# Mixture-of-experts results added as whole tiles in a row of six, and up-weights loaded ahead of down-weights

## The chip, the cores and the metric

One Trainium2 chip, one core of it. The metric is the device time of one launch of the kernel in microseconds (us).

## What is computed

4 x 1024 tokens of 256 channels pass through a chain of layers: a half-weighted feed-forward, an attention over sets of tokens, the half feed-forward again, then a mixture-of-experts layer, a linear attention, and the mixture-of-experts layer once more. Everything is float32 outside; the two mixture layers are what the change is about. Cut to that layer:

```python
probs = softmax(gelu([xf, stats(xf)] @ r1_w.T + r1_b) @ r2_w.T)
topp, topi = top_k(probs, 2)
score = where(routed, probs, -inf)
idx = argsort(-score, axis=0)[:cap].T        # 32 experts, the best 160 tokens of each
w = take_along_axis(Wc.T, idx, 1) * valid
up = einsum('eci,eji->ecj', xf[idx], w_up)    # 256 -> 2 x 512
gate, upv = split(up, 2)
ye = einsum('ecj,eoj->eco', silu(gate) * upv, w_down)
out = zeros((T, C)).at[idx.reshape(-1)].add((w[..., None] * ye).reshape(-1, C))
...
out = out + einsum('tg,tgo->to', gw, ay)      # 16 adapters, one for each pair of experts
x = x + 0.5 * out
```

A token is in the lists of at most two experts, once as its first choice and once as its second.

## The kernel before

The stages run one after the other on the one core, with a barrier between them; each mixture layer has a router stage and then a stage of its own made by `dispatch`, which first runs the programs of `route` (choosing) and then those of `experts` (computing). `dispatch` stands twice in the program: the first one adds into the DRAM tensor `x_sum`, which the next stage reads back, the second one into `out`, the kernel's output. Before each, the router has stored the tokens' residual there, so the experts' results are only added.

**Tiling.** Experts are taken in quads of four (`EQ`). An expert has 160 slots; a quad's 640 slots are five tiles (`ST_TILES`) of 128 rows: tiles 0 to 3 hold the first 128 slots of one expert each, tile 4 holds the last 32 slots of all four. `TWO` groups them as (0, 1), (2, 3), (4). There are eight quads; two quads make a turn, and there are four turns. Turns 0 and 1 are written out, because the second half of the experts is still being chosen beside them (the steps of `with_steps`), turns 2 and 3 are a hardware loop.

**TensorE's order** is the list `ORDER`, the same for all engines: transposes of the gathered rows (`x`), up-projection of an expert in five pairs (`up`: four of the expert, the fifth of its adapter), down-projection (`down`), transposes of a quad's results (`y`). The up-projection of expert n+1 stands ahead of the down-projection of expert n. The results of the first quad of a turn are turned and weighed between the up-pairs of the sixth expert; of the second quad, tiles 0 and 1 after the first up-pair of the eighth expert and the rest at the end of the turn. `up` waits at its first pair for both weights of its expert (`w_in[k]`, L2237) and for its adapter (`a_in`).

**Weights.** There are four buffers for experts' weights and two for adapters'. SyncE (`sync`, L2147 on) waits until the down-projection of expert n is through and then issues the up-weights (L1308) and down-weights (L1309) of expert n+4 into the same buffers, and after every second expert the adapter's two parts (L1313, L1314) that its pair n+4, n+5 of the other quad needs.

**GpSimd (POOL)** issues the indirect DMAs, all through one queue, in the order of a loop over quads: gather of quad q+2 (five, L1302), then `add(q)`. For quad 4 the gather waits for the second half's lists (`slots_made`). An add is an indirect DMA that adds 128 rows of 256 floats to the rows that its indices name (L2195). Since an accumulating DMA reads and then writes, two additions to one row must not be under way at once. Before, each tile is added twice, first with the indices of the slots that are their token's first choice, then with those that are its second; slots that don't belong to a phase go to spare rows behind the 4096 tokens. Within a phase no row occurs twice. POOL waits at the start of `add(q)` for all DMAs of quad q-1 and between the phases for all DMAs of the phase before. Only the last quad adds its tiles 0 and 1 whole (`whole`, all slots at once) and one after the other, and its other three in two phases.

**The index lists** are made on VectorE by `lists` (L1464 on) once for each half of the experts: `gather_i`, `scatter_i` and, for the second half only, `whole`.

```python
pool.wait_ge(y_out[1 - q], 16 * ST_TILES * 2 * ((quad - 1) // 2 + 1))
pool.sem_inc(y_free[1 - q], 1)
```

These two lines open `add` for every quad but the first: the buffer of the quad before is handed back to ScalarE when its DMAs have landed.

Of the kernel before, what the change touches and what calls it, by code (L numbers as in the profile page):

```python
# [17 lines left out]
ALU = mybir.AluOpType  # L18
# [7 lines left out]
P = 128  # L26
# [1126 lines left out]
EXPERTS, INTER, GROUPS_A, A_INTER = 32, 512, 16, 128  # L1153
# [6 lines left out]
EQ = 4  # L1160
# [12 lines left out]
ROUNDS = len(HIGH) + len(LOW)  # L1173
TWO = [(0, 1), (2, 3), (4,)]
ALONE = TWO[0]
SIDE, HOTS = 4, 8


# [85 lines left out]
class Moe:  # L1264
# [3 lines left out]
    def __init__(self, nc, s, name, up_dram, down_dram, aup_dram, adown_dram, out=None):  # L1268
        self.st = st = Stage(nc, name)
        self.drams = up_dram, down_dram, aup_dram, adown_dram  # L1270
        self.w_up = [st.sb(f"w_up{k}", [P, CC, 2 * INTER]) for k in range(EQ)]
        self.w_down = [st.sb(f"w_down{k}", [P, INTER // P, C]) for k in range(EQ)]
        self.a_up = [st.sb(f"a_up{k}", [P, CC, 2 * A_INTER]) for k in range(EQ // 2)]
        self.a_down = [st.sb(f"a_down{k}", [P, C]) for k in range(EQ // 2)]
        self.prob = st.sb("prob", [P, TILES, EXPERTS])
        self.of_pick = st.sb("of_pick", [P, QUADS_E, ST_TILES, 2])
        self.gather_i = st.sb("gather_i", [P, SLOT_TILES], I32)
        self.scatter_i = st.sb("scatter_i", [P, QUADS_E * 2 * ST_TILES], I32)
        self.w_in = [st.sem(f"w_in{k}") for k in range(EQ)]
        self.a_in = [st.sem(f"a_in{k}") for k in range(EQ // 2)]  # L1280
        self.x_kept = st.sem("x_kept")
        self.total = s.x_sum if out is None else out
# [20 lines left out]
                                        bass.IndirectOffsetOnAxis(ap=self.gather_i[:, at:at + 1], axis=0),  # L1303
                                        bounds_check=TOKENS - 1, oob_is_err=True).then_inc(self.x_in[q][i], 16)

    def load_expert(self, sp, e, k):
        up_dram, down_dram = self.drams[0:2]
        sp.dma_start(self.w_up[k][:], up_dram[bass.ds(e, 1)].rearrange("o p c j -> (o p) c j")).then_inc(self.w_in[k], 16)  # L1308
        sp.dma_start(self.w_down[k][:], down_dram[bass.ds(e, 1)].rearrange("o p c j -> (o p) c j")).then_inc(self.w_in[k], 16)  # L1309

    def load_adapter(self, sp, g, k):
        aup_dram, adown_dram = self.drams[2:4]
# [4 lines left out]
class Choice:  # L1317
# [146 lines left out]
    def lists(self, v):  # L1464
        nc, s, m, chain = self.nc, self.s, self.m, self.chain
        of_pick = m.of_pick[:, self.quads * self.half:self.quads * (self.half + 1)]
        gather_i = m.gather_i[:, self.tiles * self.half:self.tiles * (self.half + 1)]
        scatter_i = m.scatter_i[:, 2 * self.tiles * self.half:2 * self.tiles * (self.half + 1)]
        held, token, added, spare = self.held, self.token, self.added, self.spare
        v.wait_ge(self.listed, 1)  # L1470
        by_quad = held[:].rearrange("p n (q k) -> p n q k", k=ST_TILES)
        width = VALUES * HALF
        main = s.ps[:, self.bank, 0:width].rearrange("p (n q k) -> p n q k", n=VALUES, k=EQ)
        tail = s.ps[0:CAP - P, self.bank, width:2 * width].rearrange("p (n q k) -> p n q k", n=VALUES, k=EQ)
        nc.vector.tensor_copy(by_quad[:, :, :, 0:EQ], main)
        for k in range(EQ):
            ins = nc.vector.tensor_copy(by_quad[(CAP - P) * k:(CAP - P) * (k + 1), :, :, EQ], tail[:, :, :, k])
        chain.link(ins)
        of_quad = token[:].rearrange("p (q k) -> p q k", k=ST_TILES)
        first, second = of_pick[:, :, :, 0], of_pick[:, :, :, 1]  # L1480
        chain.link(nc.vector.scalar_tensor_tensor(out=token[:], in0=held[:, 0], scalar=float(P), in1=held[:, 1],
                                                  op0=ALU.mult, op1=ALU.add))
        chain.link(nc.vector.tensor_scalar(second, of_quad, float(TOKENS), None, ALU.is_gt))
        chain.link(nc.vector.scalar_tensor_tensor(out=of_quad, in0=second, scalar=-float(TOKENS), in1=of_quad,
                                                  op0=ALU.mult, op1=ALU.add))
        nc.vector.tensor_scalar(gather_i, token[:], -1.0, 0.0, ALU.add, ALU.max).then_inc(self.rows_known, 1)
        nc.vector.tensor_scalar(first, second, -1.0, 1.0, ALU.mult, ALU.add)
        chain.link(nc.vector.tensor_tensor(added[:, :, 1], of_quad, second, ALU.mult))
        chain.link(nc.vector.tensor_tensor(added[:, :, 0], of_quad, added[:, :, 1], ALU.subtract))
        if self.half:  # L1490
            spare_no = s.spare_no[:].rearrange("p (o k) -> p o k", o=1).broadcast_to([P, self.quads, ST_TILES])
            chain.link(nc.vector.scalar_tensor_tensor(out=self.of_any[:], in0=of_quad, scalar=0.0, in1=spare_no,
                                                      op0=ALU.is_equal, op1=ALU.mult))
            nc.vector.scalar_tensor_tensor(out=self.whole[:], in0=of_quad, scalar=-1.0, in1=self.of_any[:],
                                           op0=ALU.add, op1=ALU.add)
        spare_no = s.spare_no[:].rearrange("p (o k) -> p o k", o=1).broadcast_to([P, 2 * self.quads, ST_TILES])
        chain.link(nc.vector.scalar_tensor_tensor(
            out=spare[:].rearrange("p q i k -> p (q i) k"), in0=added[:].rearrange("p q i k -> p (q i) k"), scalar=0.0,
            in1=spare_no, op0=ALU.is_equal, op1=ALU.mult))
        nc.vector.scalar_tensor_tensor(  # L1500
            out=scatter_i, in0=added[:].rearrange("p q i k -> p (q i k)"), scalar=-1.0,
            in1=spare[:].rearrange("p q i k -> p (q i k)"), op0=ALU.add, op1=ALU.add).then_inc(self.slots_made, 1)
# [434 lines left out]
def route(nc, s, st, m, room):  # L1937
# [15 lines left out]

    def sync(sp):
        for k in range(EQ):
            m.load_expert(sp, k, k)
            if k % 2 == 0:
                m.load_adapter(sp, k // 2, k // 2)
        sp.wait_ge(shared, 1)
        sp.dma_start(share_view, share[:]).then_inc(shares_out, 16)  # L1960
        sp.wait_ge(shares_out, 16)
# [112 lines left out]
def experts(nc, s, st, m, y):  # L2074
# [2 lines left out]


    sb, sem = st.sb, st.sem
    w_up, w_down, a_up, a_down, w_in, a_in = m.w_up, m.w_down, m.a_up, m.a_down, m.w_in, m.a_in  # L2080
    of_pick, scatter_i, total, x_kept, xg, x_in = m.of_pick, m.scatter_i, m.total, m.x_kept, m.xg, m.x_in
    QE = EQ * CAP
    TURNS = EXPERTS // (2 * EQ)
# [63 lines left out]
    def sync(sp):  # L2147
# [2 lines left out]
            sp.sem_inc(y_free[q], 1)  # L2150

        def turn(t, last):
            down = [u_down[n].after(t) if isinstance(t, int) else sp.to_reg(u_down[n].after(t)) for n in range(2 * EQ)]
            for n in range(2 * EQ):
                if not (last and n >= EQ):

                    sp.wait_ge(full[u_down[n].bank], down[n])
                    m.load_expert(sp, t * 2 * EQ + n + EQ, n % EQ)
                    if n % 2:
                        m.load_adapter(sp, t * EQ + n // 2 + EQ // 2, n % EQ // 2)  # L2160

# [6 lines left out]
    def gpsimd(pool):  # L2168
# [8 lines left out]
        def add(quad):  # L2177
# [2 lines left out]
            q, t = quad % 2, quad // 2  # L2180
            first, second = ([scatter_i[:, (quad * 2 + i) * ST_TILES + k:(quad * 2 + i) * ST_TILES + k + 1]
                              for k in range(ST_TILES)] for i in range(2))
            phases = [list(enumerate(first)), list(enumerate(second))]
            if quad == QUADS_E - 1:
                phases = [[(k, late.whole[:, late.quads - 1, k:k + 1])] for k in ALONE] + [of[len(ALONE):] for of in phases]
            if quad > 0:
                pool.wait_ge(y_out[1 - q], 16 * ST_TILES * 2 * ((quad - 1) // 2 + 1))
                pool.sem_inc(y_free[1 - q], 1)
            done = 2 * ST_TILES * t
            for phase in phases:  # L2190
                if done > 2 * ST_TILES * t:
                    pool.wait_ge(y_out[q], 16 * done)
                for k, rows in phase:
                    pool.wait_ge(taken[u_y[q, k // 2].bank], u_y[q, k // 2].after(t))
# [1 line left out]
                                                 y[:, q, k, :], None, bounds_check=TOKENS + SPARE - 1, oob_is_err=True,  # L2196
                                                 compute_op=ALU.add).then_inc(y_out[q], 16)
                    done += 1

        gather(1)  # L2200
        late.lows(pool)
        pool.wait_ge(x_kept, 16 * GROUPS)
        for quad in range(QUADS_E):
            if quad + 2 == QUADS_E // 2:
                pool.wait_ge(late.slots_made, 1)
            if quad + 2 < QUADS_E:
                gather(quad + 2)
            add(quad)
        for q in range(2):
            pool.wait_ge(y_out[q], 16 * (ST_TILES * 2 * TURNS - q * len(ALONE)))  # L2210

    def tensor(pe):
        def turn_x(t, q):
# [20 lines left out]
        def up(t, n, i):  # L2234
            q, k = n // EQ, n % EQ
            if i == 0:
                pe.wait_ge(w_in[k], 64 * t + 32 * q + 32)  # L2237
                pe.wait_ge(a_in[k // 2], 64 * t + 32 * q + 32)
                if k == 0:
                    for j in range(len(TWO)):  # L2240
# [12 lines left out]

        def down(t, n):
            k, u = n % EQ, u_down[n]
            pe.wait_ge(taken[u.bank], u.before(t))
            for o in range(CC):
                for i in range(PAIRS):
# [635 lines left out]
```

## Time and profile before

| | us |
|---|---|
| median of 3 runs | 1873.26 |
| lowest, highest | 1869.15, 1877.28 |
| the profiled execution, its own time | 1868.12 |
| its span in the trace | 1866.3 |

The profile is of one execution. Its span goes from the first instruction to the last; 1.8 us of the execution's own time lie around it. The expert work of the first dispatch lies between about 849 and 1178 us of the span, that of the second between about 1528 us and the end. Engines: PE is TensorE (PEld its weight loads, which overlap), DVE VectorE, ACT ScalarE, POOL GpSimd, SP SyncE. A line number is that of the kernel's text. Indirect DMAs show on POOL with the time in which POOL issued them, not with the transfer's.

### The profile page before, as it was taken

To read this page: it belongs to the slowest core of one execution; us is meant where nothing else is said; L and a number is where in the kernel's file an instruction comes from. 1 tells how busy PE (TensorE), PEld (TensorE's weight loads), DVE (VectorE), ACT (ScalarE), POOL (GpSimd) and SP (SyncE) were. 2 spreads that over 40 slices of the span, in tenths; PEclk is the share of its full clock that TensorE was granted. 3 is DMA by queue.
4 is the path that set the end of the run, shared out by engine and by line. 5 is a ranking of instruction groups with operands and counts; after the bars stand their busy time and mean duration, and the time that the engine had idled before them with its cause. 6 is when DMAs were issued, how large, how long until landed. Compare 5 with 4: busy or idle time off the path is not lost. (4 is left out here: it accounts for less than half of the span.)

```text
span 1866.3 us, 26972 instructions
## 1 busy us (share of the span) xinstructions
PE 1513.1 (81%) x9510; PEld 1155.0 (62%) x9510; DVE 955.5 (51%) x2606; ACT 713.5 (38%) x1741; POOL 564.8 (30%) x459
## 2 busy tenths in 40 slices
PE   1789979999999578448999998389994549998994
PEld 1656644555554455338988998255552539888994
DVE  5666577788874396774441111356555754521120
ACT  0122217666667276324523232014333425322331
POOL 2443130000000342203536464322111231636445
PEclk9889989999999898558999999699996559999997
DMA  3013373324210032304869895400113125969774
GB/s 99 17 74 110 119 130 76 78 50 92 49 38 2 1 102 80 152 6 124 247 180 248 229 251 110 132 30 27 46 46 139 51 42 182 234 214 242 226 221 47
DMA packets 113488, 212.06 MB, mean 114 GB/s; under 512 B 20085, under 2 KB 79386, under 8 KB 104154
## 3 DMA queue, kind: packets, MB, share of 16 engines
q1 hardware_dynamic: 87066, 178.93, 30.1%
q0 software_dynamic: 26304, 31.60, 11.0%
q8 instruction: 68, 1.11, 0.2%
q14 instruction: 50, 0.41, 0.1%
HBM read 158.71 MB, written 51.38 MB: 113 GB/s over the span
## 5 line engine op out<-in xcount | busy, mean ns | idle before, releaser
L910 DVE TENSOR_REDUCE attnm_top<-psum 128x1 f32<-128x384 f32 (+3 forms) x384 | 212.8, 597 | 57.4 <-PE psum L995 53.3
L1132 ACT ACTIVATE attnm_prob<-psum 128x512 f32<-128x512 f32 (+1 forms) x384 | 192.1, 530 | 89.7 <-PE psum L1005 83.1
L2250 PE MATMUL psum<-moe2e_xgT,moe_w_up 128*128 128x160 f32 x1024 | 154.2, 306 | 8.2 <-issue 6.2
L2195 POOL DMA_INDIRECT out<-moe2e_y,moe_scatter_i x76 | 118.9, 1565 | 136.6 <-ACT moe2e_y L2328 82.1
L2195 POOL DMA_INDIRECT x_sum<-moe1e_y,moe_scatter_i x76 | 119.5, 1573 | 132.1 <-ACT moe1e_y L2328 70.1
L2373 DVE SCALAR_TENSOR_TENSOR moe2e_h<-moe2e_gate,psum 128x160 f32<-128x160 f32 x160 | 50.4, 321 | 211.4 <-ACT moe2e_gate L2302 170.5
L2250 PE MATMUL psum<-moe1e_xgT,moe_w_up 128*128 128x160 f32 x1024 | 153.0, 305 | 5.4 <-issue 4.1
L2373 DVE SCALAR_TENSOR_TENSOR moe1e_h<-moe1e_gate,psum 128x160 f32<-128x160 f32 x160 | 50.5, 321 | 207.0 <-ACT moe1e_gate L2302 173.1
L2250 PEld LDWEIGHTS psum<-moe2e_xgT,moe_w_up 128*128 128x128 f32 x1024 | 145.7, 195 | 11.0 <-issue 11.0
L2250 PEld LDWEIGHTS psum<-moe1e_xgT,moe_w_up 128*128 128x128 f32 x1024 | 144.3, 193 | 8.4 <-issue 8.3
L1302 POOL DMA_INDIRECT moe_xg<-xn_rows,moe_gather_i x80 | 84.2, 1053 | 172.1 <-issue 73.9
L896 POOL TENSOR_TENSOR attnm_tail_v<-attnm_v_tail,attnm_tail_p 128x256 f32<-128x256 f32 x32 | 19.9, 622 | 344.5 <-PE psum L1047 284.9
L993 PE MATMUL psum<-attn_mask_ts,ident_bf 128*128 128x128 bf16 x512 | 105.7, 227 | 10.1 <-DVE attnm_top L910 7.0
L995 PE MATMUL psum<-attnm_k_hat,attnm_q_hat 96*128 96x512 bf16 (+3 forms) x384 | 107.7, 310 | 0.0
L1005 PE MATMUL psum<-attnm_q_hat,attnm_k_hat 99*128 99x512 bf16 (+1 forms) x288 | 98.4, 345 | 1.4 <-ACT attnm_prob L1132 0.6
L2302 ACT ACTIVATE moe2e_gate<-psum 128x160 f32<-128x160 f32 x160 | 47.3, 302 | 113.1 <-PE psum L2250 100.8
L2302 ACT ACTIVATE moe1e_gate<-psum 128x160 f32<-128x160 f32 x160 | 47.4, 302 | 109.0 <-PE psum L2250 98.9
L2262 PE MATMUL psum<-moe2e_h,moe_w_down 128*128 128x160 f32 x512 | 80.4, 300 | 2.0 <-ACT moe2e_yT L2310 1.4
L2262 PE MATMUL psum<-moe1e_h,moe_w_down 128*128 128x160 f32 x512 | 80.4, 300 | 2.0 <-ACT moe1e_yT L2310 2.0
L993 PEld LDWEIGHTS psum<-attn_mask_ts,ident_bf 128*128 128x128 bf16 x512 | 50.3, 100 | 49.4 <-issue 24.3
L1018 PE MATMUL psum<-attnm_prob,attn_v_aug 128*32 128x512 f32 (+1 forms) x768 | 78.7, 527 | 0.0
L2262 PEld LDWEIGHTS psum<-moe2e_h,moe_w_down 128*128 128x128 f32 x512 | 72.9, 190 | 2.8 <-ACT moe2e_yT L2310 2.0
(418 smaller groups left out, 3216.7 us busy)
## 6 DMA issues: line engine op xcount, KB each, us to landing
moe_w_up<-in_expert_up SPq DMA_DIRECT2D x64, 1024.0 KB
moe_w_down<-in_expert_down SPq DMA_DIRECT2D x64, 512.0 KB
attnm_q_hat<-q_parts SPq DMA_DIRECT2D x72, 128.0 KB, 4.6
moe_a_up<-in_adapter_up SPq DMA_DIRECT2D x32, 256.0 KB
q_parts<-attnf_q_part SPq DMA_DIRECT2D x12, 512.0 KB, 2.8
attnm_k_hat<-k_parts SPq DMA_DIRECT2D x72, 64.0 KB, 2.3
x_res<-in_x SPq DMA_DIRECT2D x8, 512.0 KB, 8.7
v_tails<-attnf_v_tail SPq DMA_DIRECT2D x4, 1024.0 KB, 3.9
```

The source lines that it names most:

```text
L910: nc.vector.tensor_reduce(top[:, n // QUADS % 2, tiles[0]:tiles[-1] + 1, hh:hh + 1], s.ps[:, u.bank, 0:len(tiles) * width].rearrange("p (t ...
L993: nc.tensor.matmul(out[:, width - P:width], s.identb[:], o.mask_ts[:, tile % 2, :], start=(i == 0), stop=False, skip_group_check=True)
L995: ins = nc.tensor.matmul(out, q_hat[r][0:MROW, h, tile * P:(tile + 1) * P], k_hat[r][0:MROW, h, 0:width], start=False, stop=True, skip_gro ...
L1005: nc.tensor.matmul(s.ps[:, u.bank, at:GROUP], k_hat[r][0:MROW + NPART, h, j * P:(j + 1) * P], q_hat[r][0:MROW + NPART, h, g * GROUP + at:( ...
L1018: ins = nc.tensor.matmul(s.ps[32 * h:32 * h + 32, u.bank, at:GROUP], o.v_aug[:, first:first + 32], prob[:, i % NPROB, at:GROUP], start=(j ...
L1132: nc.scalar.activation(prob[:, i % NPROB, at:GROUP], s.ps[:, u.bank, at:GROUP], ACT.Exp).then_inc(taken[u.bank], 1)
L1302: pool.indirect_dma_start(self.xg[:, q, k, :], None, self.rows, bass.IndirectOffsetOnAxis(ap=self.gather_i[:, at:at + 1], axis=0), bounds_ ...
L2195: nc.gpsimd.indirect_dma_start(total, bass.IndirectOffsetOnAxis(ap=rows, axis=0), y[:, q, k, :], None, bounds_check=TOKENS + SPARE - 1, oo ...
L2250: ins = nc.tensor.matmul(s.ps[:, u.bank, half * CAP:(half + 1) * CAP], lhsT, xgT[:, q, c, k * CAP:(k + 1) * CAP], start=(c == 0), stop=(c ...
L2262: ins = nc.tensor.matmul(s.ps[:, u.bank, o * CAP:(o + 1) * CAP], lhsT, h[:, n % 2, i, :], start=(i == 0), stop=(i == PAIRS - 1))
L2302: nc.scalar.activation(gate[:, i, :], s.ps[:, u.bank, 0:CAP], ACT.Silu).then_inc(silu, 1)
L2373: nc.vector.scalar_tensor_tensor(out=h[:, n % 2, i, :], in0=gate[:, i, :], scalar=1.0 if i < INTER // P else SCALE_A, in1=s.ps[:, u.bank, ...
```

## The change

The additions of a quad are made in other pieces. Tiles 0 to 3 hold one expert each, so no token occurs twice in one of them: each is added whole, by one DMA, and alone, the next one issued when it has landed. Tile 4, with slots of four experts, is added as before in two phases. So a quad has six additions, each waiting for the one before, where it had ten in two phases of five. The last quad stays as it was: two whole, then three and three. `whole` is now made for both halves of the experts. The counts that POOL waits for follow (`ADDS = EQ + 2`).

SyncE loads up-weights and down-weights separately, each with its own semaphores. The up-weights of expert n+4 are issued once the fourth up-pair of expert n is through, the down-weights and the adapter as before once its down-projection is. TensorE waits for the up-weights and the adapter ahead of the up-projection, and for the down-weights ahead of the down-projection.

```diff
+ADDS = EQ + 2
...
-        self.w_in = [st.sem(f"w_in{k}") for k in range(EQ)]
+        self.up_in, self.down_in = ([st.sem(f"{n}_in{k}") for k in range(EQ)] for n in ("up", "down"))
...
-    def load_expert(self, sp, e, k):
-        up_dram, down_dram = self.drams[0:2]
-        sp.dma_start(self.w_up[k][:], up_dram[bass.ds(e, 1)].rearrange("o p c j -> (o p) c j")).then_inc(self.w_in[k], 16)
-        sp.dma_start(self.w_down[k][:], down_dram[bass.ds(e, 1)].rearrange("o p c j -> (o p) c j")).then_inc(self.w_in[k], 16)
+    def load_up(self, sp, e, k):
+        sp.dma_start(self.w_up[k][:], self.drams[0][bass.ds(e, 1)].rearrange("o p c j -> (o p) c j")).then_inc(self.up_in[k], 16)
+
+    def load_down(self, sp, e, k):
+        sp.dma_start(self.w_down[k][:], self.drams[1][bass.ds(e, 1)].rearrange("o p c j -> (o p) c j")).then_inc(self.down_in[k], 16)
...
-        if self.half:
-            spare_no = ...
+        spare_no = ...
+        chain.link(nc.vector.scalar_tensor_tensor(out=self.of_any[:], in0=of_quad, scalar=0.0, in1=spare_no,
+                                                  op0=ALU.is_equal, op1=ALU.mult))
+        nc.vector.scalar_tensor_tensor(out=self.whole[:], in0=of_quad, scalar=-1.0, in1=self.of_any[:],
+                                       op0=ALU.add, op1=ALU.add)
...
             for n in range(2 * EQ):
                 if not (last and n >= EQ):
-
+                    sp.wait_ge(full[u_up[n, INTER // P - 1].bank], up[n])
+                    m.load_up(sp, t * 2 * EQ + n + EQ, n % EQ)
                     sp.wait_ge(full[u_down[n].bank], down[n])
-                    m.load_expert(sp, t * 2 * EQ + n + EQ, n % EQ)
+                    m.load_down(sp, t * 2 * EQ + n + EQ, n % EQ)
                     if n % 2:
                         m.load_adapter(sp, t * EQ + n // 2 + EQ // 2, n % EQ // 2)
...
-            phases = [list(enumerate(first)), list(enumerate(second))]
-            if quad == QUADS_E - 1:
-                phases = [[(k, late.whole[:, late.quads - 1, k:k + 1])] for k in ALONE] + [of[len(ALONE):] for of in phases]
+            of = m.choices[quad // late.quads]
+            whole = [of.whole[:, quad % late.quads, k:k + 1] for k in range(ST_TILES)]
+            alone = len(ALONE) if quad == QUADS_E - 1 else EQ
+            phases = [[(k, whole[k])] for k in range(alone)] + [[(k, rows[k]) for k in range(alone, ST_TILES)]
+                                                                  for rows in (first, second)]
             if quad > 0:
-                pool.wait_ge(y_out[1 - q], 16 * ST_TILES * 2 * ((quad - 1) // 2 + 1))
+                pool.wait_ge(y_out[1 - q], 16 * ADDS * ((quad - 1) // 2 + 1))
                 pool.sem_inc(y_free[1 - q], 1)
-            done = 2 * ST_TILES * t
+            done = ADDS * t
             for phase in phases:
-                if done > 2 * ST_TILES * t:
+                if done > ADDS * t:
                     pool.wait_ge(y_out[q], 16 * done)
...
         def up(t, n, i):
             q, k = n // EQ, n % EQ
             if i == 0:
-                pe.wait_ge(w_in[k], 64 * t + 32 * q + 32)
+                pe.wait_ge(up_in[k], 32 * t + 16 * q + 16)
...
         def down(t, n):
             k, u = n % EQ, u_down[n]
+            pe.wait_ge(down_in[k], 32 * t + 16 * (n // EQ) + 16)
```

## Rows read from the trace of the kernel before

**Rows 1.** Page, part 1: busy time, share of the span, instructions.

```profile
PE 1513.1 (81%) x9510; PEld 1155.0 (62%) x9510; DVE 955.5 (51%) x2606; ACT 713.5 (38%) x1741; POOL 564.8 (30%) x459
```

**Rows 2.** Windows: busy us per engine, granted clock, DMA share, GB/s.

```profile
1688.00:1769.00 81.00, 74.06 (x520) 72.44 (x520) 13.35 (x44) 22.61 (x73) 40.65 (x30) 0.96 0.81 223
...
1728.00:1730.00 2.00, 2.00 (x9) 2.00 (x8) 0.32 (x1) 0.30 (x1) 0.00 (x0) 0.50 0.64 260
```

**Rows 3.** Timeline of PE: start, us, instruction, idle time before it.

```profile
1045.11 6.28 PE L2250 MATMUL psum<-moe1e_xgT,moe_w_up 128*128 128x160 f32 x32 [2.42 <-issue]
...
1665.73 4.58 PE L2250 MATMUL psum<-moe2e_xgT,moe_w_up 128*128 128x160 f32 x32 [1.50 <-issue]
...
1714.19 4.51 PE L2250 MATMUL psum<-moe2e_xgT,moe_w_up 128*128 128x160 f32 x32
...
1726.68 7.47 PE L2250 MATMUL psum<-moe2e_xgT,moe_w_up 128*128 128x160 f32 x32 [4.17 <-issue]
```

**Rows 4.** Timeline of POOL, end of the second dispatch.

```profile
1815.30 1.57 POOL L2195 DMA_INDIRECT out<-moe2e_y,moe_scatter_i  x1 [21.22 <-ACT moe2e_y L2328]
...
1822.76 1.55 POOL L2195 DMA_INDIRECT out<-moe2e_y,moe_scatter_i  x1 [0.30 <-issue]
...
1827.31 1.55 POOL L2195 DMA_INDIRECT out<-moe2e_y,moe_scatter_i  x1 [2.99 <-DMA out<-moe2e_y,moe_scatter_i]
...
1839.38 1.55 POOL L2195 DMA_INDIRECT out<-moe2e_y,moe_c_whole  x1 [3.08 <-DMA out<-moe2e_y,moe_scatter_i]
...
1843.99 1.55 POOL L2195 DMA_INDIRECT out<-moe2e_y,moe_c_whole  x1 [3.05 <-ACT moe2e_y L2328]
...
1860.63 1.55 POOL L2195 DMA_INDIRECT out<-moe2e_y,moe_scatter_i  x1 [0.30 <-issue]
```

**Rows 5.** Timeline of SP, the load behind the second expert of a turn.

```profile
1714.39 0.33 SPq L1308 DMA_DIRECT2D moe_w_up<-in_expert_up  x1
...
1715.24 0.43 SPq L1313 DMA_DIRECT2D moe_a_up<-in_adapter_up  x1
```

**Rows 6.** Windows of 2 us: load with scatters, load alone, scatter alone.

```profile
1750.00:1752.00 2.00, 2.00 (x17) 2.00 (x16) 0.47 (x3) 0.61 (x2) 0.43 (x1) 1.00 1.03 369
...
1806.00:1808.00 2.00, 2.00 (x17) 2.00 (x17) 0.64 (x2) 0.61 (x2) 0.00 (x0) 1.00 0.96 408
...
1846.00:1848.00 2.00, 0.00 (x0) 0.00 (x0) 0.00 (x0) 0.00 (x0) 0.00 (x0) 0.50 0.63 66
```

**Rows 7.** Timeline of DVE, in the lists of the first half.

```profile
1516.49 0.20 DVE L1497 SCALAR_TENSOR_TENSOR moe_c_spare<-moe_c_added,spare_no 128x40 f32<-128x40 f32 x1
```

**Rows 8.** Timeline of POOL, trains of adds during loads.

```profile
1004.46 1.56 POOL L2195 DMA_INDIRECT x_sum<-moe1e_y,moe_scatter_i  x1 [0.30 <-issue]
...
1016.35 1.63 POOL L2195 DMA_INDIRECT x_sum<-moe1e_y,moe_scatter_i  x1 [3.62 <-DMA x_sum<-moe1e_y,moe_scatter_i]
...
1748.88 1.55 POOL L2195 DMA_INDIRECT out<-moe2e_y,moe_scatter_i  x1 [0.30 <-issue]
...
1757.10 1.55 POOL L2195 DMA_INDIRECT out<-moe2e_y,moe_scatter_i  x1 [6.66 <-DMA out<-moe2e_y,moe_scatter_i]
```

**Rows 9.** Timeline of POOL, quad 6 of the first dispatch.

```profile
1132.69 1.56 POOL L2195 DMA_INDIRECT x_sum<-moe1e_y,moe_scatter_i  x1 [21.10 <-ACT moe1e_y L2328]
```

**Rows 10.** Timeline of POOL, after the second half's lists.

```profile
975.70 1.09 POOL L1302 DMA_INDIRECT moe_xg<-xn_rows,moe_gather_i  x1 [23.75 <-DVE moe_scatter_i L1500]
...
1654.65 1.10 POOL L1302 DMA_INDIRECT moe_xg<-xn_rows,moe_gather_i  x1 [23.55 <-DVE moe_scatter_i L1500]
...
1661.37 1.62 POOL L2195 DMA_INDIRECT out<-moe2e_y,moe_scatter_i  x1 [0.30 <-issue]
```

**Rows 11.** Timeline of POOL and PE: a gather and the transposes after it.

```profile
1522.50 1.01 POOL L1302 DMA_INDIRECT moe_xg<-xn_rows,moe_gather_i  x1 [0.30 <-issue]
...
1526.57 0.69 PE L2221 MATMUL psum<-ident,moe_xg 128*128 128x128 f32 x2 [0.43 <-DMA moe_xg<-xn_rows,moe_gather_i]
...
1787.09 0.41 PE L2221 MATMUL psum<-ident,moe_xg 128*128 128x128 f32 x2 [0.33 <-ACT moe2e_xgT L2318]
```

More of the change, by code:

```diff
@@ L1489, in lists @@
         chain.link(nc.vector.tensor_tensor(added[:, :, 0], of_quad, added[:, :, 1], ALU.subtract))
-        if self.half:
[L1491 to L1495, printed above, removed]
+        spare_no = s.spare_no[:].rearrange("p (o k) -> p o k", o=1).broadcast_to([P, self.quads, ST_TILES])
+        chain.link(nc.vector.scalar_tensor_tensor(out=self.of_any[:], in0=of_quad, scalar=0.0, in1=spare_no,
+                                                  op0=ALU.is_equal, op1=ALU.mult))
+        nc.vector.scalar_tensor_tensor(out=self.whole[:], in0=of_quad, scalar=-1.0, in1=self.of_any[:],
+                                       op0=ALU.add, op1=ALU.add)
         spare_no = s.spare_no[:].rearrange("p (o k) -> p o k", o=1).broadcast_to([P, 2 * self.quads, ST_TILES])
@@ L1955, in sync @@
         for k in range(EQ):
-            m.load_expert(sp, k, k)
+            m.load_up(sp, k, k)
+            m.load_down(sp, k, k)
             if k % 2 == 0:
@@ L2079, in experts @@
     sb, sem = st.sb, st.sem
-    w_up, w_down, a_up, a_down, w_in, a_in = m.w_up, m.w_down, m.a_up, m.a_down, m.w_in, m.a_in
+    w_up, w_down, a_up, a_down = m.w_up, m.w_down, m.a_up, m.a_down
+    up_in, down_in, a_in = m.up_in, m.down_in, m.a_in
     of_pick, scatter_i, total, x_kept, xg, x_in = m.of_pick, m.scatter_i, m.total, m.x_kept, m.xg, m.x_in
@@ L2152, in turn, with reached @@
         def turn(t, last):
-            down = [u_down[n].after(t) if isinstance(t, int) else sp.to_reg(u_down[n].after(t)) for n in range(2 * EQ)]
+            def reached(u):
+                value = u.after(t)
+                return value if isinstance(t, int) else sp.to_reg(value)
+            up = [reached(u_up[n, INTER // P - 1]) for n in range(2 * EQ)]
+            down = [reached(u_down[n]) for n in range(2 * EQ)]
             for n in range(2 * EQ):
                 if not (last and n >= EQ):
+                    sp.wait_ge(full[u_up[n, INTER // P - 1].bank], up[n])
+                    m.load_up(sp, t * 2 * EQ + n + EQ, n % EQ)
                     sp.wait_ge(full[u_down[n].bank], down[n])
-                    m.load_expert(sp, t * 2 * EQ + n + EQ, n % EQ)
+                    m.load_down(sp, t * 2 * EQ + n + EQ, n % EQ)
                     if n % 2:
@@ L2198, in add @@
                     done += 1
+            return done
         gather(1)
@@ L2202, in gpsimd @@
         pool.wait_ge(x_kept, 16 * GROUPS)
+        added = {}
         for quad in range(QUADS_E):
@@ L2207, in gpsimd @@
                 gather(quad + 2)
-            add(quad)
+            added[quad % 2] = add(quad)
         for q in range(2):
-            pool.wait_ge(y_out[q], 16 * (ST_TILES * 2 * TURNS - q * len(ALONE)))
+            pool.wait_ge(y_out[q], 16 * added[q])
     def tensor(pe):
```

## The prediction

> **What bounds the kernel now.** I read the page first: PE is busy 81% of the span, POOL 30% [rows 1]. The averages say that TensorE matters; they do not say where the change acts. So I took the windows of one full turn of the second dispatch (two quads, eight experts): of 81 us PE is busy 74, and the 16 DMA engines 0.81 [rows 2]. The matmuls are the bound there, DMA is close behind, and POOL, at half, has slack. Three things break this picture. (1) The timeline of PE has holes where the up-projection of a turn's fifth expert begins: 4.17, 1.50 and 2.42 us of "issue" [rows 3], which is a wait for weights or adapter that the profile doesn't name. After the two long ones the 32 up-matmuls take 7.47 and 6.28 us where undisturbed ones take 4.51, and in the window after the longer hole the granted clock is 0.50, the lower level of 1.2 GHz [rows 2]: it fell while PE idled. (2) After PE's last work POOL alone runs on: the adds of quad 6 begin at 1815.30 and the last add of quad 7 is issued at 1860.63 [rows 4]. (3) Each add and each gather goes through POOL's one queue in a fixed order, gather for quad q+2 before the adds of quad q.
>
> The second dispatch ends the kernel, and behind the first stands a barrier and a stage that reads the sum, so both tails count in full.
>
> **Loads (SP's queue).** The load that follows the second expert (n = 1) shows what the long hole was. Up- and down-weights of the sixth (n + 4 = 5) are issued from 1714.39, the adapter's up-part of n = 4 and 5 at 1715.24 [rows 5]; PE goes on at 1726.68 [rows 3], 11.4 us later. It is the adapter that came last: it stands behind 1.5 MB of weights, beside scatters and gathers. An alone-running load moves 408 GB/s at a DMA share of 0.96; one scatter alone fills 0.63 of 2 us, thus 1.26 us of all 16 engines, for 128 KB [rows 6]. One expert's weights (1024 + 512 KB, and half of 384 KB by the shapes in the code, 1.77 MB) cost 4.34 us. A quad thus asks for 17.4 us of weights, 12.6 us of ten scatters, and its gathers.
>
> After the change the up-weights of expert n+4 are issued as soon as the up-matmuls of n are done. Since PE runs up(n) ahead of down(n-1), SP passes this new wait immediately after the load that follows down(n-1): one expert (some 8 us) earlier. Behind the waiting instruction stand the down-weights and adapter, both of which wait for a later event anyway, so they lose nothing. The adapter has 0.5 MB ahead of it, not 1.5: 2.6 us less at 408 GB/s. And six scatters per quad in place of ten take 5.0 us of DMA away. Against a longest hole of 4.17 us these two are enough; I take all three holes as gone: in the second dispatch 4.17 + (7.47 - 4.51) + 1.50 = 8.63 us, in the first 2.42 + (6.28 - 4.51) = 4.19 us. PE's added wait for the down-weights is free: they are issued as before and wanted later than before. SP's further issues are the same in number.
>
> **DVE.** The first half's lists get two operations over 20 columns, each at most like the 0.20 us row over 40 [rows 7], 0.4 us per dispatch. The gather indices are published ahead of them and the first gathers and weight copies cover them: 0. Without that cover, +0.8 us in all.
>
> **Adds (POOL's queue).** Per quad 0 to 6 four scatters and their issue go: 28 per dispatch, at 1.86 us of POOL each ((1822.76 - 1815.30)/4, [rows 4]). But two phases become six, each waiting for the one before to land. Call the step from one lone scatter's issue to the next one's L. With nothing else on the DMA engines L is 4.61 us (1839.38 to 1843.99, [rows 4]). Quad 6 now needs 1839.38 - 1815.30 = 24.08 us before quad 7 can begin. Quad 7 is unchanged. No trace shows a lone scatter among weight loads. From below it is 4.61. From above take the fifth of a train: unloaded 4.55 [rows 4], in a load 8.22, at the double load of a turn's end 11.89 [rows 8]. These two carry the delay of five scatters, so the excesses 3.67 and 7.34 are 0.7 and 1.5 per scatter. The share beside the loads falls with four scatters gone, so I take 1.0 over the 4.61: L = 5.6 in the loaded turns, with 4.6 and 6.4 as ends. For quad 6, whose loads are over after the first step, 5.6 + 5 x 4.61 = 28.65 us: the tail grows by 4.57 us. I take the same in the first dispatch, where quad 6 begins at 1132.69 [rows 9].
>
> The Trainium skill, DMA: Bandwidth & Descriptors, section on the anatomy of one DMA, fits a DMA of this path as 2.0 us and bytes over 436 GB/s, an estimate of 2.3 us for 128 KB. With the 1.55 us of issue that would be 3.85 us a step and six steps of 23.1 us, a tail shorter than now; the row's 4.61 us speaks against it, and I go by the row.
>
> Does POOL keep up in the turns? It can't start the gather of quad 4 before the second half's lists are made: 1654.65, and the adds of quad 2 begin at 1661.37, so five gathers are 6.72 us [rows 10]. From there, per quad, an add holds POOL 5L + 1.86 and the next gather 6.72. Quad 5 has all landed at 1661.37 + 3 x 8.58 + 21L = 1687.1 + 21L. Quad 6's results are there at 1815.30 - 8.63 = 1806.67: enough if L is at most 5.69. The first dispatch, by the same sum from 975.70 [rows 10]: 1008.2 + 21L against 1128.50, L up to 5.73. The gather of quad 7 starts at 1680.4 + 15L; its fifth part is issued 5.4 us later and lands 4.07 us after that (1522.50 to 1526.57), and PE wants it at 1787.09 - 8.63 = 1778.5 [rows 11]: L up to 5.9. At 5.6 all hold, with 2 us to spare.
>
> **Sum:** second dispatch -8.63 + 4.57 = -4.1, first -4.19 + 4.57 = +0.4, together -3.7 us. The profiled execution took 1868.12 us in all, which makes 1864.4; it lies 5.1 below the median of the runs. Against that median of 1873.26 the forecast is 1869.6.
>
> **Rivals.** *The chain of adds becomes the bound (slower).* Place: POOL's queue from quad 2 to quad 5. Price: 21 us per us of L in each dispatch, from L = 5.7. At 6.0 quad 6 begins 6.4 and 5.6 us late, in sum +8.3 (1881.6); at 6.2, +16.7 (1890); at 6.4, +25 (1898). For it: my L stands only 0.1 below the point, the 11.89 us row, and gathers that lie in the same queue ahead of the first step. Against it: DMA share 0.81 falls, and a stalled PE also asks for fewer weights, which shortens L. The same page, section on latency, puts memory latency at 0.2 us usually and 2 us at high load; an estimate by it is L = 6.4 in the loads, hence 1898. The 4.61 us row bears out a fixed part, its growth with load no row isolates.
>
> *Runs with longer stalls gain more (faster).* The median run is 5.1 us over the profiled one. If that is more waiting for weights, it goes too, and with a first tail step of 4.61 (1 us less per dispatch) the gain is 3.7 + 2.0 + 5.1 = 10.8: 1862.5. For it: the hole is 4.17, 2.42 or 1.50 in like places, thus depends on timing.
>
> *The early load does nothing.* If the holes end with the adapter, whose issue stays behind down(n+1), they may stay, and only both tails' +9.1 remains: 1882.4. Against it: what stands ahead of the adapter shrinks by 1 MB.
>
> **Numbers.** Forecast 0.48; late chain 0.31, of it 0.07 within 8.3 us; longer stalls 0.15; holes stay 0.06. A half per cent, 9.4 us, is about what a measurement tells from no change. Faster: 0.15. Same: 0.48 + 0.07 + 0.05 = 0.60. Slower: 0.24 + 0.01 = 0.25. The range goes from the faster rival's 1862 to L = 6.1 of the slower one (+12.5), 1886, with the DVE's 0.8 and a little rounding, 1887. The forecast's own range is 1866 to 1872.
>
> **What would show it.** PE's holes before the fifth expert gone, its up-matmuls at 4.51 us throughout; up-weights issued some 8 us ahead of their down-weights; DMA share of a turn about 0.7; POOL busy down by 56 x 1.57 = 88 us; single adds spaced 5 to 6 us in the turns and 4.6 in the tails; quad 6 taking 28 to 29 us. I am wrong if the spacing exceeds 5.7 in the mean and quad 6's first add waits on the landing of quad 5 and not on ScalarE, or if PE waits at its transposes for a gather; or if the hole at the fifth expert remains.

## The result, and the profile after

The changed kernel takes 1891.8 us in the median of four runs (1885.6 to 1902.0), the kernel before beside it 1873.0: a ratio of 1.0105, 95% interval 1.0055 to 1.0155. The forecast of 1869.6 us is missed, and 1891.8 lies above the range. The profiled execution has a span of 1891.6 us against 1866.3. First the page after, parts 1 and 4 (busy time; the chain that ended last), and below it part 4 of the page before:

```profile
PE 1513.6 (80%) x9510; PEld 1154.5 (61%) x9510; DVE 956.1 (51%) x2610; ACT 713.0 (38%) x1741; POOL 477.1 (25%) x403
...
DMA 8%; PE 7%; issue 3%; DVE 2%; ACT 2%; POOL 1%; POOLq 0%; DVEq 0%; ACTq 0%
```

```profile
PE 14%; issue 2%; DVE 2%; ACT 2%; DMA 1%; POOL 1%; POOLq 0%; DVEq 0%; ACTq 0%
```

TensorE does the same work, 1513.6 us against 1513.1 [rows 1]. POOL is busy 88 us less, as 56 fewer issues make it. But DMA now leads the chain, with 8% of the span where it had 1%. The windows of turns 2 and 3 of the second dispatch (busy us per engine, granted clock, DMA share, GB/s) say in which turn the time went; the third line is turn 3 before:

```profile
1706.00:1780.00 74.00, 70.79 (x520) 69.55 (x520) 13.51 (x44) 22.42 (x72) 27.46 (x21) 1.00 0.77 228
1780.00:1864.00 84.00, 71.42 (x512) 69.88 (x510) 13.18 (x42) 22.13 (x71) 28.53 (x20) 0.96 0.50 121
...
1769.00:1843.00 74.00, 70.95 (x521) 69.56 (x520) 13.10 (x42) 23.01 (x73) 35.79 (x24) 1.00 0.70 177
```

Turn 2, 81 us long before [rows 2], is 74 us: the holes are closed. Turn 3 lasts 84 us in the window, 74 before, with PE busy 71 in both. The timeline of PE has both, the up-projection of turn 2's fifth expert and the transposes of quads 5 and 7:

```profile
1721.75 0.44 PE L2233 MATMUL psum<-ident,moe_xg 128*128 128x128 f32 x2 [0.89 <-DMA moe_xg<-xn_rows,moe_gather_i]
...
1738.33 4.51 PE L2262 MATMUL psum<-moe2e_xgT,moe_w_up 128*128 128x160 f32 x32
...
1802.11 1.12 PE L2233 MATMUL psum<-ident,moe_xg 128*128 128x128 f32 x4 [7.54 <-DMA moe_xg<-xn_rows,moe_gather_i]
```

No idle time stands at the fifth expert, and its 32 matmuls take 4.51 us (7.47 in [rows 3]). But quad 7's transposes wait 7.54 us for a gather, where [rows 11] had none. The timeline of POOL shows why, from quad 4 to the end of quad 6:

```profile
1761.13 1.62 POOL L2205 DMA_INDIRECT out<-moe2e_y,moe_c_whole  x1 [0.30 <-issue]
1767.91 1.58 POOL L2205 DMA_INDIRECT out<-moe2e_y,moe_c_whole  x1 [5.16 <-DMA out<-moe2e_y,moe_c_whole]
1774.10 1.56 POOL L2205 DMA_INDIRECT out<-moe2e_y,moe_c_whole  x1 [4.61 <-DMA out<-moe2e_y,moe_c_whole]
1780.31 1.55 POOL L2205 DMA_INDIRECT out<-moe2e_y,moe_c_whole  x1 [4.64 <-ACT moe2e_xgT L2331]
1784.97 1.55 POOL L2205 DMA_INDIRECT out<-moe2e_y,moe_scatter_i  x1 [3.11 <-DMA out<-moe2e_y,moe_c_whole]
1791.85 1.55 POOL L2205 DMA_INDIRECT out<-moe2e_y,moe_scatter_i  x1 [5.33 <-DMA out<-moe2e_y,moe_scatter_i]
1793.71 1.09 POOL L1303 DMA_INDIRECT moe_xg<-xn_rows,moe_gather_i  x1 [0.30 <-issue]
...
1800.40 1.62 POOL L2205 DMA_INDIRECT out<-moe2e_y,moe_c_whole  x1 [0.30 <-issue]
...
1814.72 1.55 POOL L2205 DMA_INDIRECT out<-moe2e_y,moe_c_whole  x1 [3.01 <-DMA out<-moe2e_y,moe_c_whole]
1824.57 1.55 POOL L2205 DMA_INDIRECT out<-moe2e_y,moe_scatter_i  x1 [8.29 <-DMA out<-moe2e_y,moe_c_whole]
...
1836.56 1.55 POOL L2205 DMA_INDIRECT out<-moe2e_y,moe_c_whole  x1 [4.91 <-DMA out<-moe2e_y,moe_scatter_i]
...
1864.90 1.55 POOL L2205 DMA_INDIRECT out<-moe2e_y,moe_c_whole  x1 [3.15 <-DMA out<-moe2e_y,moe_scatter_i]
```

The lone adds stand 4.7 to 6.9 us apart in quad 4, so the gather of quad 7 is first issued at 1793.71; the step from 1814.72, in quad 5, is 9.85 us. Quad 6 begins at 1836.56, released by quad 5's landing and not by ScalarE as in [rows 4]. Its six steps, to quad 7's first add at 1864.90, then take 28.34 us, 24.08 before. SP's timeline, at the step of 9.85 us:

```profile
1813.96 0.33 SPq L1311 DMA_DIRECT2D moe_w_down<-in_expert_down  x1
1814.33 0.43 SPq L1315 DMA_DIRECT2D moe_a_up<-in_adapter_up  x1
1814.81 0.43 SPq L1316 DMA_DIRECT2D moe_a_down<-in_adapter_down  x1
1815.28 0.43 SPq L1308 DMA_DIRECT2D moe_w_up<-in_expert_up  x1
```

Down-weights, adapter and the next up-weights, 1.97 MB, go out in one piece, and the add of 128 KB is issued in the middle of them. How long that add and the up-weights took to land (`after`, lines of their instructions):

```profile
L2205 POOL DMA_INDIRECT out<-moe2e_y,moe_c_whole x1: 1552/1552/1552, 1814.7 to 1814.7; - x1
...
DMA to landing us min/median/max: 9.1/9.1/9.1
...
L1308 SPq DMA_DIRECT2D moe_w_up<-in_expert_up x1: 430/430/430, 1815.3 to 1815.3; - x1
...
DMA to landing us min/median/max: 9.0/9.0/9.0
```

So the add lands at 1823.8 us, half a microsecond ahead of the up-weights; the lone add issued at 1810.16 landed after 3.8. The loads are slowed as well. A run described below, `e6_six_in_tail`, issues the same piece while POOL issues nothing; its up-weights landed after 7.0 us. A window of 5 us from each, first `after`, then `e6_six_in_tail`, shows the rate:

```profile
1816.00:1821.00 5.00, 5.00 (x39) 5.00 (x38) 1.28 (x4) 1.21 (x4) 0.28 (x1) 1.00 0.93 283
...
1790.00:1795.00 5.00, 5.00 (x39) 5.00 (x38) 1.29 (x4) 1.21 (x4) 0.00 (x0) 1.00 0.95 357
```

Over quads 2 to 5 the 20 steps within a quad have a mean of 6.30 us in the second dispatch and 6.49 in the first.

### The profile page after: what moved, and what is told of

Its sections match the earlier page's. It is cut to its first block and busy times, and to the rows that moved or that the text cites. A ratio compares the mean times of both kernels' runs of the same rounds, so it can differ in the third digit from the quotient of the medians.

```text
span 1891.6 us, 26920 instructions
## 1 busy us (share of the span) xinstructions
PE 1513.6 (80%) x9510; PEld 1154.5 (61%) x9510; DVE 956.1 (51%) x2610; ACT 713.0 (38%) x1741; POOL 477.1 (25%) x403
## 5 line engine op out<-in xcount | busy, mean ns | idle before, releaser
L2205 POOL DMA_INDIRECT x_sum<-moe1e_y,moe_c_whole x30 | 47.2, 1575 | 147.0 <-DMA x_sum<-moe1e_y,moe_c_whole 96.0
L2205 POOL DMA_INDIRECT out<-moe2e_y,moe_c_whole x30 | 47.4, 1579 | 141.5 <-DMA out<-moe2e_y,moe_c_whole 81.0
L2275 PEld LDWEIGHTS psum<-moe1e_h,moe_w_down 128*128 128x128 f32 x512 | 72.9, 190 | 2.8 <-ACT moe1e_yT L2323 1.6
```

The lines of the kernel that those rows point to most:

```text
L2205: nc.gpsimd.indirect_dma_start(total, bass.IndirectOffsetOnAxis(ap=rows, axis=0), y[:, q, k, :], None, bounds_check=TOKENS + SPARE - 1, oo ...
L2275: ins = nc.tensor.matmul(s.ps[:, u.bank, o * CAP:(o + 1) * CAP], lhsT, h[:, n % 2, i, :], start=(i == 0), stop=(i == PAIRS - 1))
```

## The experiments

Two theories stood after the result. A: six adds in a row are too slow for POOL's queue while weights are loaded; the early loads help. B: the early loads collide with adds and gathers, and make the loss. Ratios are to the kernel before on the same chip, with 95% intervals.

**Each half of the change alone.** In `e1_loads_only` the adds are as before:

```diff
-            alone = len(ALONE) if quad == QUADS_E - 1 else EQ
+            alone = len(ALONE) if quad == QUADS_E - 1 else 0
-ADDS = EQ + 2
+ADDS = 2 * ST_TILES
```

> Only the early up-weights; the adds stay ten DMAs in two phases. Theory A (the loss is the chain of six adds on POOL's queue, which falls behind among the loads): TensorE's holes before the fifth expert are gone (8.6 us in the second dispatch, 4.2 in the first), the tail keeps its 24 us for quad 6, so 1860 to 1868 us against 1873. Theory B (the loss comes from the loads issued earlier, which collide with the adds and gathers): 1880 us or more, adds of a quad landing later than the 8.2 us of before.

Measured: 1853.4 us, ratio 0.9909 (0.9889 to 0.9929), below what theory A expected. Theory B falls. In `e2_adds_only` the loads are as before:

```diff
-                    sp.wait_ge(full[u_up[n, INTER // P - 1].bank], up[n])
-                    m.load_up(sp, t * 2 * EQ + n + EQ, n % EQ)
                     sp.wait_ge(full[u_down[n].bank], down[n])
+                    m.load_up(sp, t * 2 * EQ + n + EQ, n % EQ)
...
+                pe.wait_ge(down_in[k], 32 * t + 16 * q + 16)
```

> Only the six adds in a row; up- and down-weights are issued together after the down-projection, as before. Theory A: lone steps of 6 us and more among the loads, gathers of quads 5 and 7 late, TensorE waiting at its transposes, quad 6 begun on the landing of quad 5: 1888 to 1905 us, the holes of before on top where the gathers leave them. Theory B: below 1880 us, with steps near 5 us.

Measured: 1910.3 us, 1.0196 (1.0153 to 1.0239), steps of 6.4 and 6.5 us in the first and second dispatch (this order holds from here on). So the long steps don't come from the earlier loads, and by the ratios the early loads are worth about 17 us here too. PE has holes again: 0.81 us in the first dispatch, three longer ones in the second, two of them before a fifth expert and the last before a seventh. Now the profile names what ends them, which it couldn't before (timeline of PE, `e2_adds_only`):

```profile
1692.31 6.26 PE L2261 MATMUL psum<-moe2e_xgT,moe_w_up 128*128 128x160 f32 x32 [2.68 <-DMA moe_a_down<-in_adapter_down]
...
1752.81 6.29 PE L2261 MATMUL psum<-moe2e_xgT,moe_w_up 128*128 128x160 f32 x32 [1.99 <-DMA moe_a_down<-in_adapter_down]
...
1775.52 7.50 PE L2261 MATMUL psum<-moe2e_xgT,moe_w_up 128*128 128x160 f32 x32 [3.38 <-DMA moe_a_down<-in_adapter_down]
```

Each ends on the adapter's second part, and the up-matmuls behind take 6.26 to 7.50 us.

**Was it the adapter also in the kernel before?** `e5_adapter_first` exchanges two lines of it:

```diff
-                    m.load_expert(sp, t * 2 * EQ + n + EQ, n % EQ)
                     if n % 2:
                         m.load_adapter(sp, t * EQ + n // 2 + EQ // 2, n % EQ // 2)
+                    m.load_expert(sp, t * 2 * EQ + n + EQ, n % EQ)
```

> The kernel before with one pair of loads exchanged: after every second expert the adapter's two parts are issued ahead of the expert's weights and not behind them. If the holes before the fifth expert ended with the adapter, as the prediction had it, they close, and the time comes near that of the early up-weights alone: 1853 to 1862 us. If they ended with the expert's own weights, which now stand behind 0.4 MB more, they stay or grow: 1870 us or more.

Measured: 1852.5 us, 0.9903 (0.9881 to 0.9925). So the adapter was the cause also there. In its timeline of PE the up-matmuls of turn 2's fifth expert follow without idle time:

```profile
1713.36 4.51 PE L2250 MATMUL psum<-moe2e_xgT,moe_w_up 128*128 128x160 f32 x32
```

**Fewer steps.** `e3_four_steps` has `alone = len(ALONE)` in every quad.

> The changed kernel with every quad added as the last one is: tiles 0 and 1 whole and alone, then tiles 2 to 4 in two phases of three: eight DMAs in four steps. Theory A: per quad POOL is held 3 steps of 6.3 and 5 issues of 1.86, 28 us, and 6.7 for the gathers, 35 us, less than a quad's 37 us of matmuls: it keeps up, no gather is late, the tail is some 1.8 us longer than before in each dispatch: 1866 to 1872 us. Theory B: as slow as the changed kernel, 1882 us or more.

Measured: 1859.0 us, 0.9929 (0.9910 to 0.9948), faster than expected, as `e1_loads_only` was. It is 5.6 us over the early loads alone by the medians and 3.7 by the ratios; quad 6 took 1.6 and 1.3 us longer in the traces. POOL keeps up.

**The tail's part.** `e6_six_in_tail` is `e1_loads_only` with quad 6 alone in six steps.

> Early up-weights, all adds in two phases of five, but quad 6 in six steps: the tail's share of the six steps alone. Theory A: each dispatch ends 27.7 - 24.1 = 3.6 us later than with the loads alone, and nothing else moves: 1853.4 + 7 = 1860 us. If the tails carry the loss, 1880 us or more.

Measured: 1862.3 us, 0.9946 (0.9929 to 0.9962), 8.9 us over `e1_loads_only`, which ran on another chip; by the ratios 0.37% or 6.9 us. Quad 6 waits for ScalarE again and needs 27.17 and 27.44 us, 3.3 more than in `e1_loads_only` in each dispatch (timeline of POOL, second dispatch):

```profile
1807.83 1.55 POOL L2205 DMA_INDIRECT out<-moe2e_y,moe_c_whole  x1 [20.30 <-ACT moe2e_y L2341]
...
1835.27 1.55 POOL L2205 DMA_INDIRECT out<-moe2e_y,moe_c_whole  x1 [3.18 <-DMA out<-moe2e_y,moe_scatter_i]
```

**What makes a step long.** `e4_light_loads` keeps the six steps and leaves out most of the weights' traffic, so that its results are not the kernel's (`load_part` fetches the slice [:, 0:1, 0:128] of each weight):

```diff
-                    m.load_up(sp, t * 2 * EQ + n + EQ, n % EQ)
+                    load_part(w_up, m.drams[0], t * 2 * EQ + n + EQ, n % EQ, up_in)
...
-                    m.load_down(sp, t * 2 * EQ + n + EQ, n % EQ)
+                    load_part(w_down, m.drams[1], t * 2 * EQ + n + EQ, n % EQ, down_in)
```

> The changed kernel with the weights loaded within the turns cut to a sixteenth of the up-part and an eighth of the down-part of each expert (the rest of the buffers keeps the first quad's weights); adapters, gathers and adds are whole. It leaves out most of the weight traffic. Theory A with contention as the cause of the long steps: all lone adds 4.6 to 5.0 us apart, no late gather, quad 6 begun when its results are there, 1864 to 1870 us. If the steps are long of themselves (POOL's waits, HBM rows), they stay at 6 us and more and the time at 1885 us or more.

Measured: 1862.4 us, 0.9947 (0.9931 to 0.9964); steps of 4.64 and 4.72 us in the mean, the same time as `e6_six_in_tail`. So a step is not long of itself, but beside the weights' traffic. Once the chain keeps up, the six steps cost their tails and no more. In quad 4 (timeline of POOL):

```profile
1732.17 1.62 POOL L2208 DMA_INDIRECT out<-moe2e_y,moe_c_whole  x1 [5.89 <-ACT moe2e_y L2344]
1736.80 1.58 POOL L2208 DMA_INDIRECT out<-moe2e_y,moe_c_whole  x1 [3.00 <-DMA out<-moe2e_y,moe_c_whole]
1741.73 1.56 POOL L2208 DMA_INDIRECT out<-moe2e_y,moe_c_whole  x1 [3.36 <-DMA out<-moe2e_y,moe_c_whole]
...
1755.82 1.55 POOL L2208 DMA_INDIRECT out<-moe2e_y,moe_scatter_i  x1 [2.91 <-DMA out<-moe2e_y,moe_scatter_i]
```

`e8_half_up` loads `w_up[k][:, 0:1, :]` only, half of the up-weights, and so leaves out a third of the expert weights.

> The changed kernel with half of each expert's up-weights loaded within the turns (the other half of the buffer keeps the first quad's); it leaves out a third of the expert weights' traffic. Theory A with contention: long steps become shorter, the mean of the loaded steps 5.3 us (4.6 with hardly any weights, 6.3 with all), below the 5.7 at which POOL keeps up: 1860 to 1868 us. If the steps depend on the presence of a load and not on its length, the mean stays over 6 us and the time over 1880 us.

Measured: 1864.6 us, 0.9957 (0.9941 to 0.9974), steps of 5.37 and 5.36 us: below 5.7, and POOL keeps up; quad 6 waits for ScalarE.

`e11_loads_apart` has all the bytes, but in two pieces:

```diff
-            up = [reached(u_up[n, INTER // P - 1]) for n in range(2 * EQ)]
+            apart = [u_up[n + 1, 2] if n + 1 < 2 * EQ else u_up[n, INTER // P - 1] for n in range(2 * EQ)]
+            up = [reached(u) for u in apart]
```

> The changed kernel with the up-weights of expert n+4 issued not right behind the loads that follow down(n-1), but some 3.3 us later, after the third up-pair of expert n+1; the bytes and the six steps are the same, the load comes in two pieces and not in one of up to 2 MB. If a lone add is held back for as long as a piece of load runs, a shorter piece holds it back less: mean of the loaded steps some 5.6 us in place of 6.3, and 1866 to 1878 us. If the share of the DMA engines decides and not the length of a piece, the steps stay at 6.3 us and the time at 1885 us or more.

Measured: 1873.8 us, 1.0016 (1.0000 to 1.0031), steps of 5.97 and 5.89 us. The steps are 0.5 and 0.4 us shorter where I expected 0.7; the longest are still 9.0 and 8.3 us. Quad 6 begins 233.46 and 235.86 us after quad 0, 5.0 and 7.4 late. So one long piece is part of the cause, but not all of it; how much the share of the traffic does by itself is not shown.

**Late gathers or a late quad 6?** In `e7_gathers_between` the gathers of quads 3, 5, 6 and 7 are issued one by one behind the adds:

```diff
+                    if beside is not None and done - ADDS * t <= ST_TILES:
+                        gather(beside, [done - ADDS * t - 1])
...
-            if quad + 2 < QUADS_E:
+            if quad in (0, 2):
                 gather(quad + 2)
-            added[quad % 2] = add(quad)
+            added[quad % 2] = add(quad, {0: 3, 2: 5, 3: 6, 4: 7}.get(quad))
```

> The changed kernel with the gathers of quads 3, 5, 6 and 7 issued one by one behind the first five adds of quads 0, 2, 3 and 4, in the time in which POOL waits for a landing: the same six steps, without 6.7 us of gathers between the quads, and the rows of a quad are there earlier. Theory A: no transposes wait for a gather any more, and the chain from quad 2 to quad 5 is 24 steps of 6.3 to 6.6 us, 151 to 158 us, in place of some 158: 1878 to 1888 us. If the late gathers alone make the loss, 1868 us or less. If the steps grow with a gather in front of each, 1892 us or more.

Measured: 1886.4 us, 1.0057 (1.0032 to 1.0081). No transposes wait for a gather in the turns any more, but the steps are 6.62 and 6.54 us, and quad 6 begins 241.87 us after quad 0 in the second dispatch, as in the changed kernel (241.63). The late gathers are mostly a symptom beside the chain, and not its price: the time is 9 us under the changed kernel by the ratios, whose intervals overlap, and quad 6 of the first dispatch comes 3.4 us earlier.

**The best version.** `e9_both` is `e1_loads_only` with the adapter ahead of the down-weights, `e10_adapter_first_again` is `e5_adapter_first` beside it.

> Adds in two phases of five as before, early up-weights, and the adapter ahead of the down-weights. Either closes the holes alone (1853.4 and 1852.5 us), so both together bring nothing more: 1851 to 1854 us. If a rest of waiting for weights is left in either, 1850 us or less.

> The kernel before with the adapter's loads ahead of the expert's, once more beside the one with both edits: 1852.5 us, the same within 2 us.

Measured: 1855.2 us, 0.9909 (0.9889 to 0.9930), and 1856.2 us, 0.9907 (0.9887 to 0.9927). Both times lie 1 to 4 us above what was expected, but the ratios are those of the earlier runs. Three versions lie some 0.9% under the kernel before and can't be told apart; the exchange of two lines is the smallest.

## Why the prediction was wrong

**Where it failed: the step L.** The prediction took 5.6 us "among the loads" and put the point at which POOL falls behind at 5.69 and 5.73. That point was right: at 5.4 us it keeps up (`e8_half_up`), at 5.97 and 5.89 quad 6 is 5.0 and 7.4 us late (`e11_loads_apart`). L was wrong: 6.49 and 6.30 us. The mis-sized term is the excess of a lone add, set at 1.0; it measured 1.7 to 1.9. It came from dividing the excess of a train's fifth add, 3.67 and 7.34 us [rows 8], by five. (The 7.34 is also not the load's alone: POOL issued five gathers behind that add before it had landed. And 4.61 and the 1.5 give 6.1, not the 6.4 named as the upper end.)

The kernel before already had the number, without a division. From the issue of the fifth add of a quad's first phase to that of the sixth is one landing and one issue, like a lone step. Over quads 2 to 5 it is 7.04, 8.28, 8.22 and 4.51 us in the first dispatch, 6.02, 4.68, 8.22 and 4.47 in the second, 6.43 in the mean. Two of them (timeline of POOL, `before`):

```profile
1023.90 1.56 POOL L2195 DMA_INDIRECT x_sum<-moe1e_y,moe_scatter_i  x1 [0.30 <-issue]
1032.18 1.56 POOL L2195 DMA_INDIRECT x_sum<-moe1e_y,moe_scatter_i  x1 [6.71 <-DMA x_sum<-moe1e_y,moe_scatter_i]
...
1698.79 1.55 POOL L2195 DMA_INDIRECT out<-moe2e_y,moe_scatter_i  x1 [0.31 <-issue]
1703.47 1.55 POOL L2195 DMA_INDIRECT out<-moe2e_y,moe_scatter_i  x1 [3.13 <-DMA out<-moe2e_y,moe_scatter_i]
```

So in the mean a load delays the add at the end of a train about as much as a lone one. The two phases of a quad wait for two such landings, the chain for six. The single steps of 9.85 and 10.2 us, more than 5 us over a lone one, say the same.

With the measured L the prediction's own sum holds. It has quad 6 late by 1008.2 + 21 x 6.49 - 1128.50 = 16.0 us in the first dispatch; measured, quad 6 begins 245.66 us after quad 0, against 228.49 in `e6_six_in_tail`: 17.2 us. In the second it has 1687.1 + 21 x 6.30 - 1806.67 = 12.7; measured 241.63 against 228.47, 13.2 us. The signs of being wrong that it named came too: spacing over 5.7, quad 6 begun on a landing, transposes waiting for a gather.

**Which rival it was.** The chain of adds as the bound, with chance 0.31, gave 1890 us at L = 6.2 and 1898 at 6.4; the median is 1891.8. At the measured mean of 6.4 that is some 5 us too much, for the holes gave more and the tails took less than in the sum (below). The Trainium skill, DMA: Bandwidth & Descriptors, section "Latency and other measured facts", has an access to HBM take 2 us at high load in place of 0.2; the estimate of 6.4 us came from that. The trace agrees with that in the mean; but 5 us on a single step is more than its 2 us. The Trainium skill, same page, section "SWDGE vs HWDGE vs iDMA", has each DMA engine take turns between the queues that POOL's and SP's DMAs feed. The trace agrees in so far as the add and the load beside it both land late (9.1 and 9.0 us, against 3.8 and 7.0 apart). No run separates the two, so why a step grows beside a load stays open; that it does, 4.6, 5.4, 5.9 and 6.4 us for hardly any, two thirds, all in two pieces and all in one piece, is shown.

**The holes.** Right in cause and in what closes them: the adapter, issued behind 1.5 MB. The size was low. The profiled executions give 14.6 us for `e1_loads_only` (span 1851.7 against 1866.3; I counted 12.8 and left out one of 0.6), the runs some 17 to 19. That fits the rival of longer stalls: the other runs of the kernel before take about 5 us more than its profiled one, and by the ratios part of that goes too. No trace of a longer run was kept, so that it was waiting for weights is not shown.

**The tail.** Six steps for quad 6 took 27.90 and 28.34 us after (forecast 28.65), 27.17 and 27.44 in `e6_six_in_tail`. The 1.0 us for a load beside the first step was not needed: it took 4.36 and 4.54 us. The Trainium skill, DMA: Bandwidth & Descriptors, section on the anatomy of one DMA, has the fit of 2.0 us and bytes over 436 GB/s, from which the prediction made an estimate of 3.85 us with the issue. It took that for a whole step, and 27.44 us are 4.57 a step. But for the landing the trace agrees: the six adds of quad 6 in `e6_six_in_tail` (line of the add, window 1807 to 1834) landed after

```profile
DMA to landing us min/median/max: 3.7/3.8/3.9
```

What the estimate left out are the 0.8 us from the landing to the next issue.

**The account.** By ratios of 0.9909 and 0.9946, the loads give 17.0 us (in the sum 12.8), the tails take 6.9 (9.1). From 0.9946 to 1.0105 are 29.8 us, left over for the late chain; the traces have it at 17.2 + 13.2 = 30.4. The prediction had it at 0. The other points held: issues down by 56, POOL by 88 us, the up-weights earlier, DVE's two operations 0.18 us each. The DMA share of turn 2 fell to 0.77, not to the 0.7 I named.

## What to carry to other kernels

A dependent chain of DMAs is priced by its step beside the traffic that will be there, and some of its steps are far longer than the mean. The delay at the end of a batch must not be divided by the batch's number: undivided it was the price of a lone step here, 6.43 us against 6.3 to 6.5. Fewer transfers didn't pay where each had to wait for the one before: count the landings in a row, not the bytes. And before loads are made earlier, look at which of several small ones a wait ends on: here two exchanged lines did as much as the early loads with their own semaphores.

## What the runs showed of the hardware

One accumulating scatter of 128 KB takes 1.26 us of all 16 DMA engines [rows 6], as long as 0.5 MB of plain load at 408 GB/s. Issued alone it is mostly 4.4 to 4.7 us to the next, of which 1.55 is POOL's issue, some 2.25 pass until it has landed and 0.8 until the next one starts; beside loads up to 10.2. The slowing is mutual: beside one such add 1 MB of up-weights landed after 9.0 us in place of 7.0, at 283 GB/s in all in place of 357. TensorE's clock showed its lower level, 0.50 or 1.2 GHz, in the window behind the hole of 4.17 us [rows 2], and the 32 up-matmuls of an expert took 6.26 to 7.50 us behind the holes of 1.99 to 4.17 us (`e2_adds_only` and [rows 3]), 4.58 behind the one of 1.50 [rows 3].
